# Mixture-of-experts layer: expert rows added straight into the output, with tests of the late tiles nested on SyncE and GpSimd as well

## What was changed

The residual x2 is stored to the output's rows itself, and every add goes there. Pads, whose row index is T or more, are left out by a bound on the row (`bounds_check=T - 1`). `sum_rows`, its junk rows, the shifted indices (`slot_add`), the cleared `y_late` buffers, the counts of used adds and the copy out are gone. SyncE and GpSimd have nested tests of the late tiles of their own, so that no engine raises counters for tiles that aren't used. At the first unused tile they issue what is due and wait for it.

```diff
+        out_rows = out.rearrange("b l d -> (b l) d")
-        def pass_on(eng, count, n, by):
-            eng.wait_ge(count, n)
-            eng.nop(nofuse=True)
-            eng.sem_inc(count, by)
-        def wait_for_filled(eng):
...
+        def next_late(eng, t):
+            used = eng.value_load(tile_used[0:1, bass.ds(t, 1)], min_val=0, max_val=1)
             eng.nop(nofuse=True)
+            return eng.If(used == 1)
...
-                sp.dma_start(sum_dram[i * P:(i + 1) * P, :], x_res[:, i, :]).then_inc(x2_stored, 16)
+                sp.dma_start(out_rows[i * P:(i + 1) * P, :], x_res[:, i, :]).then_inc(x2_stored, 16)
...
-                    for k in range(LATE + 1):
-                        sp.dma_start(sum_dram[T + k * P:T + (k + 1) * P, :], x_res[:, 0, :]).then_inc(x2_stored, 16)
...
+            def late_tiles(t):
+                with next_late(sp, t):
+                    if t + 1 < SLOT_TILES:
+                        tile(t, t % 2)
+                        late_tiles(t + 1)
+                    else:
+                        ending(t)
+                with sp.Else():
+                    ending(t)
+                sp.nop(nofuse=True)
...
-            pool.iota(late_place[:], [[1, TC]], base=-(FULL_TILES - 1), channel_multiplier=0, **exact).then_inc(route_consts, 1)
-            for k in range(LATE):
-                pool.dma_start(late_scrap[0:1, k, :], b_out[0:8].unsqueeze(0)).then_inc(late_stored[k], 16)
...
-                pool.indirect_dma_start(out=sum_dram, out_offset=bass.IndirectOffsetOnAxis(ap=add_at[r][:].bitcast(U32), axis=0),
-                                        in_=y_sb[:, r, :], in_offset=None, compute_op=ALU.add).then_inc(y_stored[r], 16)
+                pool.indirect_dma_start(out=out_rows, out_offset=bass.IndirectOffsetOnAxis(ap=add_at[r][:].bitcast(U32), axis=0),
+                                        in_=y_sb[:, r, :], in_offset=None, bounds_check=T - 1, oob_is_err=False,
+                                        compute_op=ALU.add).then_inc(y_stored[r], 16)
...
-            for k in range(LATE):
-                pool.memset(y_late[:, k, :], 0.0).then_inc(late_cleared, 1)
...
+            def ending(t):
+                for r in range(2):
+                    pool.wait_ge(gathered[r], 16 * ((min(t, SLOT_TILES - 1) + 2 - r) // 2))
+                    pool.wait_ge(y_stored[r], 16 * (FULL_TILES // 2))
+                for k in range(t - FULL_TILES):
+                    pool.wait_ge(late_stored[k], 16)
+            def late_tiles(t):
                 late_gather(t)
                 if t == FULL_TILES:
                     pick_score(t - 1, 1)
+                add_any(t - 3)
+                with next_late(pool, t):
+                    if t + 1 < SLOT_TILES:
+                        late_tiles(t + 1)
+                    else:
+                        for done in range(t - 2, t + 1):
+                            add_any(done)
+                        ending(t + 1)
+                with pool.Else():
+                    for done in range(t - 2, t):
+                        add_any(done)
+                    ending(t)
+                pool.nop(nofuse=True)
...
-                    pass_on(act, hi_split, WQ * t + WQ, WQ * left) 
...
-            wait_for_filled(act)
-            for b in range(B):
-                act.dma_start(out[b], sum_dram[b * L:(b + 1) * L, :]).then_inc(out_stored[b], 16)
...
-            own.step(dve.tensor_scalar(late_count[:], tile_used[:, FULL_TILES:SLOT_TILES], 16, 16, ALU.mult, ALU.add))
-            own.step(dve.tensor_scalar(late_place[:], late_place[:], 0.0, float(P), ALU.max, ALU.mult))
-            own.join()
-            dve.sem_inc(late_ready, 1)
-            own.then(dve.scalar_tensor_tensor(pad_shift[:], slot_token[:], float(T), late_place[:], ALU.is_ge, ALU.mult))
-            dve.tensor_tensor(slot_add[:], pad_shift[:], slot_token[:], ALU.add).then_inc(adds_placed, 1)
```

More of the change, by code:

```diff
@@ L246, in perceiver_layer @@
         tile_new = route("tile_new", [P, TC])
-        late_place = route("late_place", [P, TC])
-        pad_shift = route("pad_shift", [P, TC])
         slot_u = small("slot_u", [P, 2 * NT], I32)
@@ L254, in perceiver_layer @@
         tile_used = small("tile_used", [1, TC], I32)
-        late_count = small("late_count", [1, LATE], I32)
         slot_token = small("slot_token", [P, TC], I32)
-        slot_add = small("slot_add", [P, TC], I32)
-        late_scrap = small("late_scrap", [1, LATE, 8], F32)
         slot_score = small("slot_score", [P, TC], F32)
@@ L279, in perceiver_layer @@
         x3_dram = nc.dram_tensor("x3_rows", (T + P, D), F32, kind="Internal").ap()
-        sum_dram = nc.dram_tensor("sum_rows", (T + (LATE + 1) * P, D), F32, kind="Internal").ap()
+        out_rows = out.rearrange("b l d -> (b l) d")
         x_loaded, h_used = [sem("x_loaded0"), sem("x_loaded1")], sem("h_used")
@@ L313, in perceiver_layer @@
         projected, cols_loaded = sem("projected"), sem("cols_loaded")
-        out_stored = [sem("out_stored0"), sem("out_stored1")]
         x3_var, x3_root, x3_scale, x3_ready, x3_turned, x3T_ready, gated = (
@@ L335, in perceiver_layer @@
         placed = sem("placed")
-        adds_placed, late_ready, late_cleared = sem("adds_placed"), sem("late_ready"), sem("late_cleared")
         late_stored = [sem(f"late_stored{k}") for k in range(LATE)]
@@ L369, in out_slot @@
             return 4 * (NWIN * b + w) + g
-        def pass_on(eng, count, n, by):
-            eng.wait_ge(count, n)
+        def next_late(eng, t):
+            used = eng.value_load(tile_used[0:1, bass.ds(t, 1)], min_val=0, max_val=1)
             eng.nop(nofuse=True)
-            eng.sem_inc(count, by)
-        def wait_for_filled(eng):
-            for r in range(2):
-                eng.wait_ge(y_stored[r], 16 * (FULL_TILES // 2))
-            for k in range(LATE):
-                count = eng.value_load(late_count[0:1, bass.ds(k, 1)], min_val=16, max_val=32)
-                eng.nop(nofuse=True)
-                eng.wait_ge(late_stored[k], count)
-                eng.nop(nofuse=True)
+            return eng.If(used == 1)
         @block.sync
@@ L488, in _ @@
                     tile(2 * j + 2 - r, r)
[L489 to L497, removed]
-            for k in range(LATE):
-                sp.wait_ge(late_stored[k], 32)
-            sp.wait_ge(out_stored[0], 16)
-            sp.wait_ge(out_stored[1], 16)
+            def ending(t):
+                for q in range(2):
+                    sp.wait_ge(raw_loaded[q], 32 * t + 48)
+                for r in range(2):
+                    sp.wait_ge(b1_loaded[r], 16 * ((t + 2 - r) // 2))
+                    sp.wait_ge(b2_loaded[r], 16 * ((t + 2 - r) // 2))
+            def late_tiles(t):
[8 more added lines that the diff above has]
+                sp.nop(nofuse=True)
+            tile(FULL_TILES - 1, 1)
+            late_tiles(FULL_TILES)
         @block.gpsimd
@@ L577, in add_rows @@
                 pool.wait_ge(y_scaled, t + 1)
-                pool.tensor_copy(add_at[r][:], slot_add[:, bass.ds(t, 1)]).then_inc(placed, 1)
+                pool.tensor_copy(add_at[r][:], slot_token[:, bass.ds(t, 1)]).then_inc(placed, 1)
                 pool.wait_ge(placed, t + 1)
@@ L583, in add_rows @@
                 pool.nop(nofuse=True)
-                pool.indirect_dma_start(out=sum_dram, out_offset=bass.IndirectOffsetOnAxis(ap=add_at[r][:].bitcast(U32), axis=0),
-                                        in_=y_sb[:, r, :], in_offset=None, compute_op=ALU.add).then_inc(y_stored[r], 16)
+                pool.indirect_dma_start(out=out_rows, out_offset=bass.IndirectOffsetOnAxis(ap=add_at[r][:].bitcast(U32), axis=0),
+                                        in_=y_sb[:, r, :], in_offset=None, bounds_check=T - 1, oob_is_err=False,
+                                        compute_op=ALU.add).then_inc(y_stored[r], 16)
             pool.wait_ge(routed, 1)
-            pool.wait_ge(x2_stored, 16 * (NT + LATE + 2))
+            pool.wait_ge(x2_stored, 16 * (NT + 1))
             for r in range(2):
@@ L598, in _ @@
             pick_score(2, 0)
-            for k in range(LATE):
-                pool.memset(y_late[:, k, :], 0.0).then_inc(late_cleared, 1)
-            pool.wait_ge(adds_placed, 1)
             add_rows(0, 0, True)
@@ L620, in late_add @@
                 t = FULL_TILES + k
-                pool.wait_ge(late_cleared, LATE)
-                if k > 0:
-                    before_it = pool.value_load(late_count[0:1, bass.ds(k, 1)], min_val=16, max_val=32)
                 pool.wait_ge(y_scaled, t + 1)
                 if k > 0:
-                    pool.wait_ge(late_stored[k - 1], before_it)
+                    pool.wait_ge(late_stored[k - 1], 16)
                     pool.nop(nofuse=True)
@@ L630, in late_add, with add_any, ending @@
                         pool.wait_ge(y_stored[r], 16 * (FULL_TILES // 2))
[L631 to L635, removed]
```

(27 more changed lines are left out.)

## The computation

```python
x = x + xattn(layernorm(x), ctx_2048, mask)       # projection + state-space depooling
x = x + attn(layernorm(x))                        # windowed attention, 16 heads
x = x + ffn(layernorm(x))

def ffn(input, Wg, W1, b1, W2, b2):               # E=8, D=512, H=1024, TOP_K=2
    probs = softmax(input @ Wg)
    top_vals, top_idx = top_k(probs, 2)
    top_vals = top_vals / sum(top_vals)
    scores = sum(onehot(top_idx) * top_vals[..., None], axis=2)
    h = relu(einsum('ebsd,edh->ebsh', xm, W1) + b1)
    y = einsum('ebsh,ehd->ebsd', h, W2) + b2
    return sum(y * scores, over experts)
```

## Where the time went without the edit

| | |
|---|---|
| time, median of 3 runs | 565.05 us (563.83 to 566.17) |
| time of the profiled execution | 563.71 us |
| its span | 562.0 us |
| TensorE busy | 467.0 us (83%) |
| VectorE busy | 339.9 us (60%) |
| ScalarE busy | 207.4 us (37%) |
| GpSimd busy | 155.2 us (28%) |
| HBM read, written | 74.54 MB, 14.68 MB |

### Its profile

One profiled execution on the slowest core, in us unless ns is written; L12 is line 12 of the kernel. 1 busy time (PEld: TensorE's weight loads), 2 busy tenths in 40 slices (PEclk: granted clock), 3 DMA queues, 4 the chain that ended last, 5 costly groups with the idle time before them and its releaser, 6 DMA issues. The chain is left out here.

```text
span 562.0 us, 10185 instructions
## 1 busy us (share of the span) xinstructions
PE 467.0 (83%) x3130; PEld 364.8 (65%) x3131; DVE 339.9 (60%) x512; ACT 207.4 (37%) x248; POOL 155.2 (28%) x171
## 2 busy tenths in 40 slices
PE   0686976999998999997249999999999999999700
PEld 0563643878775556786137878888888888878600
DVE  3939669486574777896957666666256762653200
ACT  0766552310213555426024444454144442521100
POOL 1428137000000222103020543436234342321160
PEclk9897889999999999998559999999999999999965
DMA  8960000300000000296345779898537986886577
GB/s 271 390 243 2 0 0 8 143 1 2 0 1 2 2 1 2 79 345 210 135 151 177 276 239 296 276 292 272 163 104 223 313 272 193 233 256 154 120 171 223
DMA packets 35739, 87.68 MB, mean 156 GB/s; under 512 B 5264, under 2 KB 5264, under 8 KB 35664
## 3 DMA queue, kind: packets, MB, share of 16 engines
q1 hardware_dynamic: 27584, 71.90, 37.2%
q0 software_dynamic: 5376, 12.06, 10.1%
q10 hardware_dynamic: 2736, 3.17, 1.8%
HBM read 74.54 MB, written 14.68 MB: 159 GB/s over the span
## 5 line engine op out<-in xcount | busy, mean ns | idle before, releaser
L1113 DVE TENSOR_TENSOR w_lo<-w_raw,w_hi 128x2048 f32 (+1 forms) x32 | 72.6, 2289 | 16.4 <-ACT w_hi L803 14.7
L1664 PE MATMUL head_banks<-w_hi,hT_hi 128*128 x152 | 61.0, 401 | 3.8 <-DVE hT_lo L1281 3.1
L1646 PE MATMUL bank<-w_hi,xT_hi 128*128 (+1 forms) x152 | 62.0, 408 | 2.4 <-DVE xT_lo L1267 1.4
L803 ACT ACTIVATE w_hi<-w_raw 128x2048 f32 (+1 forms) x32 | 60.5, 1911 | 7.7 <-DMA w_raw<-in_L_ffn_W_dram 5.4
L1646 PE MATMUL bank<-w_lo,xT_hi 128*128 (+1 forms) x152 | 60.2, 396 | 0.0
L1664 PE MATMUL head_banks<-w_hi,hT_lo 128*128 x152 | 59.4, 391 | 0.0
L1664 PE MATMUL head_banks<-w_lo,hT_hi 128*128 x152 | 59.3, 390 | 0.0
L1088 DVE TENSOR_REDUCE neg_max<-head_banks 128x8 f32<-128x2048 f32 x16 | 36.7, 2292 | 19.5 <-PE head_banks L1496 19.5
L1646 PE MATMUL bank<-w_hi,xT_lo 128*128 (+1 forms) x152 | 47.4, 393 | 0.0
L544 POOL TENSOR_TENSOR oT_lo<-o_f,oT_hi 128x256 fp32r<-128x256 f32 x16 | 11.7, 732 | 124.0 <-DVE oT_hi L1125 124.0
L1281 DVE SCALAR_TENSOR_TENSOR hT_lo<-head_banks,hT_hi 128x512 fp32r<-128x512 f32 x38 | 24.5, 686 | 33.4 <-ACT hT_hi L827 33.4
(11 more groups left out here) (276 smaller groups left out, 957.7 us busy)
## 6 DMA issues: line engine op xcount, KB each, us to landing
w_raw<-in_L_ffn_W_dram SPq DMA_DIRECT2D x34, 1024.0 KB
b_row<-in_L_ffn_b_dram SPq DMA_DIRECT2D x23, 512.0 KB, 5.4
b_row<-in_L_ffn_b_dram SPq DMA_DIRECT2D x23, 256.0 KB, 4.3
ctx_sb<-in_ctx_dram SPq DMA_DIRECT2D x2, 2048.0 KB, 19.5
sum_rows<-x_res SPq DMA_DIRECT2D x16, 256.0 KB, 3.0
wq_raw<-in_L_attn_w_qkv_dram SPq DMA_DIRECT2D x4, 768.0 KB, 19.2
x_res<-in_x_dram SPq DMA_DIRECT2D x2, 1024.0 KB, 9.1
x_rows<-x SPq DMA_DIRECT2D x8, 256.0 KB, 3.7
```

Of the source, the lines that this page charges most:

```text
L803: act.activation(w_hi[:, bass.ds(base + q * QCOLS, QCOLS)], w_raw[:, q % 2, :], ACT.Copy).then_inc(hi_split, 1)
L1113: dve.tensor_tensor(w_lo[:, bass.ds(base + q * QCOLS, QCOLS)], w_raw[:, q % 2, :], w_hi[:, bass.ds(base + q * QCOLS, QCOLS)].bitcast(F32), ...
L1646: last = pe.matmul(banks[a], x_part[:, k, :], w[:, bass.ds(s + k * H + a * 512, 512)], start=(k == 0 and x_part is xT_hi and w is w_hi), s ...
L1664: last = pe.matmul(banks[4], h_part[:, k, :], w[:, bass.ds(s + DC * H + k * D, D)], start=(k == 0 and h_part is hT_hi and w is w_hi), stop ...
```

## Expected

The prediction took a serial tail, not an engine's throughput, to bound the kernel's end: 12.3 us saved, less 2 for nested tests, plus 1 from routing, net 11.3, giving 553.7 us from 565.05, range 549.0 to 558.5.

## Timing with the edit

The changed kernel takes 545.08 us (median of 4 runs, 542.45 to 548.65), against 564.44 us for the kernel before in the same session.

A forecast was written before the change was run, and what follows sets the result against it.

The forecast's parts named there:

- 10.3 us: At the kernel's end: 12.3 us saved by the dropped tail, less 2 us given back for leaving nested tests.
- 5.5 us of closing follow the last transfer: At the span's end: copy's second half lands near 556.5 us, span ends at 562.0; 5.5 us kept after the change.
- 5.5 + 2: After the last add's landing: 5.5 us of closing work plus 2 us for GpSimd leaving three levels of nested tests.
- 0.6 us a level: GpSimd's exit after its last wait: estimated cost of leaving each of three nested test levels, 2 us in all.
- An add lands 7.2 us after its issue: At the tail: median landing time put the last used add, issued at 537.02 us, done near 544.2.
- one chain (last used add, ScalarE's wait, copy, closing): The old kernel's end as a serial tail: add done 544.2, copy from 546.51, landed near 556.5, end 562.0 us.
- The smaller number of early stores is off the path: Early stores ahead of the experts: having fewer of them was claimed not to affect the time.
- fewer small steps in the routing return about 1 us: In the routing stage: fewer small steps should save about 1 us, an estimate without a profile row.
- In the steady loop nothing should move: GpSimd's expert loop: add issue 1.60 us, gather 1.01, idle 4.28 before the next score copy; no change expected.
- The way to the other side: In the tile loop: bound slows add issue, gathers come late, TensorE waits, ending near 568 us; chance of slower 0.03.

## Looking back

### Why the prediction fell short

The prediction had the direction right and named the copy out and the unused tiles' work as what goes. It gave 553.7 us, with 549.0 to 558.5 as its range; the kernel takes 545.08 us. The main cause of the gain is the end behind the last matmul: from the start of the last VectorE row to the end of the span it was 27.2 us in two traces of the kernel before and 11.0 to 11.2 in three of the changed one, 16 us less, out of 18.6 us by the ratio (0.967 of 564.44). The prediction counted 10.3 us for it.

- **"5.5 us of closing follow the last transfer" was the term that was mis-sized most.** It was read as 562.0 less the landing of the copy at about 556.5, and carried over to the new kernel (closing is the time from the last landing to the end of the span). But the copy wasn't what ended last. An add for an unused tile, issued at 545.84 us, landed 13.7 us later, at 559.5, and 2.5 us followed. The median landing of seven adds (7.2 us) hid two of 13.7 and 14.2. In the changed kernel 4.15 us follow the last landing, with the exit from GpSimd's nested tests, where the prediction had 5.5 + 2. That is 3.35 us of the miss. The closing is no constant either: some 0.4 us followed the last landing where only the copy was put back, and 3.2 where only the unused tiles were. What makes up the 4.15, and whether the nested tests cost anything of it, was not taken apart; no run shows the 0.6 us a level of the prediction.
- **"An add lands 7.2 us after its issue" was too much for an add alone.** The last used add took 6.7 us before, with the gather and adds for unused tiles in the same queue, and bias loads beside it, and 6.1 with the unused tiles' work put back alone; it takes 4.7 us without them, also when its pads are written. That is 2.5 us of the miss. The Trainium skill says, in "Trainium Kernel Development and Optimization", section Key Constraints, that the DMAs issued from SyncE, ScalarE and GpSimd run on the same 16 DMA engines and interleave. The traces agree: the copy's halves land in 8.2 and 10.3 us with the adds for unused tiles and a bias load in flight and in 6.0 and 7.7 us without.
- **The end was read as one chain (last used add, ScalarE's wait, copy, closing); a second chain, the adds and loads for the four unused tiles, ran beside it and ended last.** The prediction dropped that work but gave it no term. With the copy put back alone the end was 4.4 us longer than in the changed kernel, and with the unused tiles put back alone, 6.1 us longer. In the kernel before, with both, it was 16.0 us longer. So both had to go, and neither was the whole cost. The 5.5 us that neither explains alone stay open in their parts. Between the landing of the last used add and the copy ScalarE read the counts of four unused tiles, 2.8 us, which the put-back copy doesn't do. The adds for unused tiles wrote 128 junk rows each, which the put-back ones don't. And landings were slower where copy, adds and loads ran together: the first two of these adds took 7.2 and 8.5 us, the two that ran beside the copy 14.2 and 13.7.
- **"The smaller number of early stores is off the path" was wrong by the rows, and "fewer small steps in the routing return about 1 us" too.** The two nearly cancel, which was luck. From the last normalised row to the list of slots both kernels take 18.5 us, so the routing returned nothing there. One stage earlier the kernel before issues nine stores of junk rows, of which the change drops eight; behind them the stores of the normalised residual come late, and ScalarE waits for their buffers (1.80 and 1.35 us at its fifth row in the two traces, not at all there in any other). With all nine the stage took 38.95 and 38.5 us, and 37.6 us in all six traces that have one or two of them. No run put these stores back alone.
- **"In the steady loop nothing should move" held for GpSimd.** An add's issue is 1.60 us before and after, and GpSimd's idle time ahead of the score copy 4.28 and 4.21 us. With the row bound off and the pads written the kernel took 544.23 us, the same. The way to the other side, a bound that makes each add slow, didn't come.

By the traces 16 us at the end and 0.9 to 1.3 us at the early stores make 17 to 17.3 us, inside the interval of the ratio (16.4 to 20.9 us). What is left, about 1.5 us, isn't told apart from chance: spans of the changed kernel alone ran from 540.7 to 546.8 us, and its three traces have the same end and differ ahead of it. Some of it may lie in the expert tiles, which from the first result to the last but one took 211.7 and 212.6 us in two traces before and 209.3 to 210.7 in three after. The pads are not the reason: with them written it took 209.1.

### What to carry to other kernels

Before you price a removed tail, list every transfer that is still in flight in it, one by one, with issue plus landing; the median of a group hides the one that ends last. Work that is done "for nothing" on idle engines (adds of empty tiles, loads for unused tiles, fills of junk rows) isn't free once the span's end waits for it or its transfers run beside one that matters. And parts that run side by side should be put back singly and together, and just as they were: here 4.4 and 6.1 us alone stand against 16.0 together, and part of the gap is that the parts were put back in a lighter form.

### What the runs showed of the hardware

- An indirect add whose 128 rows are all out of bounds isn't free. Four of them, issued 1.9 us apart, took 1.55 to 1.59 us of issue each and landed 5.7, 4.7, 4.6 and 2.9 us after it began, with bias loads running beside them. The add of a part-filled tile, alone, lands in 4.5 to 4.7 us. The Trainium skill, "DMA: Bandwidth & Descriptors", section "Anatomy of one DMA — SWDGE (gpsimd) path", puts a fixed part of about 2.0 us on every such transfer, whatever its size; the 2.9 us for no row at all, counted from the start of the 1.55 us of issue, is in keeping with that, though no run parts the two.
- TensorE's granted clock can fall in the last product of the experts, or not, in the same program. TensorE had waited 3.11 us for its operand in the first trace of either kernel. In that of the kernel before the granted clock stayed at 1.00 (2.4 GHz) from 520 to 536 us, and the matmuls took 0.39 us; in that of the changed kernel its mean was 0.89 there and 0.50 (1.2 GHz) from 529.4 to 531.9 us, where the matmuls took 0.63 us, and the chain of waits has the whole product so:

```profile
528.27 7.35 PE head_banks L1639 x24
```

  The two last rows of `y_late` are 9.70 us apart in the first trace of before and 11.35 in the second, and 11.32, 11.31 and 9.71 in the three of after: about 1.6 us by chance.
